# Attention kernel for one core: each block's row maxima found and spread by VectorE instead of VectorE and TensorE

## What was changed

VectorE transposes squares of 32 by 32 only. The new `find_max` transposes `top` in squares, so that each partition holds for each of the 8 groups of 32 queries the values of 32 keys; it reduces them, moves the results of the four quadrants of partitions into the first, reduces again, and copies the result to the other three quadrants. `spread_max` transposes a broadcast of it into PSUM. `spread` has two halves now, for even and odd blocks. The copy of the maxima into `tops` is done with four small copies in `row_max`. TensorE's four transposes per block go, as does the identity. VectorE does the whole of `find_max` and `spread_max` in slot 7 of a block, where before it waited in slot 0 of the next for `turned`.

```diff
-            def turn_top(c):
-                pe.wait_ge(top_steps, TOPS * (c + 1))
-                for t in range(QT):
-                    last = nc.tensor.transpose(turned[:, P * t:P * (t + 1)], top[:, P * t:P * (t + 1)], ident[:])
-                last.then_inc(top_turned, 1)
-
-            def spread_max(c):
-                pe.wait_ge(max_found, c + 1)
-                if c > 0:
-                    pe.wait_ge(shifted, GB * c)
-                for t in range(QT):
-                    own = tops[:, c % 2, t, 0:1].broadcast_to([P, P])
-                    last = nc.tensor.transpose(spread[:, P * t:P * (t + 1)], own, ident[:])
-                last.then_inc(max_spread, 1)
...
             for t in range(LAG_PV, NG):
                 scores(t)
-                if t % GB == 0:
-                    turn_top(t // GB - 1)
-                    weigh(t - LAG_PV, 0, GK // 2)
-                    spread_max(t // GB - 1)
-                    weigh(t - LAG_PV, GK // 2, GK).then_inc(pv_done, 1)
-                else:
-                    weigh_all(t - LAG_PV)
...
+                weigh_all(t - LAG_PV)
...
             def find_max(c):
+                dve.wait_ge(top_steps, TOPS * (c + 1))
+                nc.vector.transpose(top[:, QB:2 * QB], top[:, 0:QB]).then_inc(top_turned, 1)
                 dve.wait_ge(top_turned, c + 1)
-                nc.vector.tensor_reduce(tops[:, c % 2, :, 0], turned[:, 0:QB].rearrange("p (t k) -> p t k", t=QT),
-                                        AX, ALU.max).then_inc(max_found, 1)
+                nc.vector.tensor_reduce(quads[:, 0], top[:, QB:2 * QB].rearrange("p (b k) -> p b k", k=SQ),
+                                        AX, ALU.max).then_inc(quads_made, 1)
+                dve.wait_ge(quads_made, c + 1)
+                for a in range(1, NQ):
+                    nc.vector.tensor_copy(quads[0:SQ, a], quads[SQ * a:SQ * (a + 1), 0]).then_inc(quads_moved, 1)
+                dve.wait_ge(quads_moved, (NQ - 1) * (c + 1))
+                nc.vector.tensor_reduce(peak[0:SQ], quads[0:SQ].rearrange("p a b -> p b a"), AX, ALU.max).then_inc(max_found, 1)
+                dve.wait_ge(max_found, c + 1)
+                for a in range(1, NQ):
+                    nc.vector.tensor_copy(peak[SQ * a:SQ * (a + 1)], peak[0:SQ]).then_inc(peak_moved, 1)
+
+            def spread_max(c):
+                dve.wait_ge(peak_moved, (NQ - 1) * (c + 1))
+                if c > 1:
+                    dve.wait_ge(shifted, GB * (c - 1))
+                nc.vector.transpose(spread[:, QB * (c % 2):QB * (c % 2 + 1)].rearrange("p (b k) -> p b k", k=SQ),
+                                    peak[:].unsqueeze(2).broadcast_to([P, QB // SQ, SQ])).then_inc(max_spread, 1)
...
             def row_max(e):
                 at = tops[:, e % 2]
+                for a in range(NQ):
+                    own = slice(SQ * a, SQ * (a + 1))
+                    nc.vector.tensor_copy(at[own, :, 0], peak[own].rearrange("p (t n) -> p n t", n=NQ)[:, a]).then_inc(tops_full, 1)
...
                 if t == GB:
                     mask_scores(t)
-                    find_max(0)
                     shift_scores(0)
...
-                if i == 0 and t > 0:
-                    find_max(t // GB - 1)
                 if t == NG - 1:
                     shift_scores(t - GB)
                 mask_scores(t)
                 if i == GB - 1:
                     running_max(t)
                     fold_max(t // GB)
+                    find_max(t // GB)
...
                 if 2 * GB <= t < NG - 1:
                     shift_scores(t - GB)
+                if i == GB - 1:
+                    spread_max(t // GB)
```

More of the change, by code:

```diff
@@ L45 @@
 MASKED = -1e9
+SQ = 32
+NQ = P // SQ
 EPS = 1e-5
@@ L79, in build @@
         blv = sb("blv", [P, D], FP32)
-        ident = sb("ident", [P, P], FP32)
         one = sb("one", [P, 4], FP32)
@@ L90, in build, with prologue @@
         prologue_ends = prologue(
-            nc, sb, pb, sem, xT, mxT, w, mask, q_dram, e_dram, k_hi, k_lo, v_hi, v_lo, g_val, blv, ident, one, consts,
+            nc, sb, pb, sem, xT, mxT, w, mask, q_dram, e_dram, k_hi, k_lo, v_hi, v_lo, g_val, blv, one, consts,
             q_raw, q_in, mask_in, q_loaded, q_hi_done, q_split, mask_loaded)
         attention(
-            nc, sb, pb, sem, x, mx, mask, out, q_dram, e_dram, k_hi, k_lo, v_hi, v_lo, g_val, blv, ident, one, consts,
+            nc, sb, pb, sem, x, mx, mask, out, q_dram, e_dram, k_hi, k_lo, v_hi, v_lo, g_val, blv, one, consts,
             q_raw, q_in, mask_in, q_loaded, q_hi_done, q_split, mask_loaded, *prologue_ends)
-def prologue(nc, sb, pb, sem, xT, mxT, w, mask, q_dram, e_dram, k_hi, k_lo, v_hi, v_lo, g_val, blv, ident, one, consts,
+def prologue(nc, sb, pb, sem, xT, mxT, w, mask, q_dram, e_dram, k_hi, k_lo, v_hi, v_lo, g_val, blv, one, consts,
              q_raw, q_in, mask_in, q_loaded, q_hi_done, q_split, mask_loaded):
@@ L326, in prologue_gpsimd @@
             nc.gpsimd.memset(g_val[:, D:OW], 1.0).then_inc(tidy, 1)
[L327 to L330, removed]
         def prologue_vector(dve):
             nc.vector.memset(zeros[:], 0.0).then_inc(zeros_made, 1)
-            dve.wait_ge(tidy, 7)
+            dve.wait_ge(tidy, 5)
             nc.vector.tensor_copy(v_hi[:, :, D:VW], one[:, 0:2].unsqueeze(1).broadcast_to([P, KT, 2])).then_inc(tidy, 1)
@@ L527, in prologue, with attention @@
     return first, last_stores, m_lo_done, q_taken, e_done
-def attention(nc, sb, pb, sem, x, mx, mask, out, q_dram, e_dram, k_hi, k_lo, v_hi, v_lo, g_val, blv, ident, one, consts,
+def attention(nc, sb, pb, sem, x, mx, mask, out, q_dram, e_dram, k_hi, k_lo, v_hi, v_lo, g_val, blv, one, consts,
               q_raw, q_in, mask_in, q_loaded, q_hi_done, q_split, mask_loaded, first, last_stores, m_lo_done, q_taken, e_done):
@@ L545, in attention @@
     top = sb("top", [P, GW], FP32)
+    quads = sb("quads", [P, NQ, QB // SQ], FP32)
+    peak = sb("peak", [P, QB // SQ], FP32)
     total = sb("total", [P, QT, OW], FP32)
@@ L566, in attention @@
     o_ps = pb("o_ps", [P, QT, 512])
-    turned = pb("turned", [P, 512])
     spread = pb("spread", [P, 512])
@@ L572, in attention @@
     slot_filled, masked, shifted = sem("slot_filled"), sem("masked"), sem("shifted")
-    top_steps, top_turned, max_found, max_spread = sem("top_steps"), sem("top_turned"), sem("max_found"), sem("max_spread")
+    top_steps, max_found, max_spread = sem("top_steps"), sem("max_found"), sem("max_spread")
+    top_turned, quads_made, quads_moved, peak_moved = sem("top_turned"), sem("quads_made"), sem("quads_moved"), sem("peak_moved")
     exp_done, hi_ready = sem("exp_done"), sem("hi_ready")
@@ L745, in _ @@
                 scores(t)
[L746 to L749, removed]
+            scores(GB + 1)
             for t in range(LAG_PV, NG):
                 scores(t)
-                if t % GB == 0:
-                    turn_top(t // GB - 1)
-                    weigh(t - LAG_PV, 0, GK // 2)
-                    spread_max(t // GB - 1)
-                    weigh(t - LAG_PV, GK // 2, GK).then_inc(pv_done, 1)
-                else:
-                    weigh_all(t - LAG_PV)
[L760 to L765, removed]
+                weigh_all(t - LAG_PV)
+            for p in range(NG - LAG_PV, NG - 2):
                 weigh_all(p)
@@ L802, in find_max @@
             def find_max(c):
+                dve.wait_ge(top_steps, TOPS * (c + 1))
+                nc.vector.transpose(top[:, QB:2 * QB], top[:, 0:QB]).then_inc(top_turned, 1)
                 dve.wait_ge(top_turned, c + 1)
-                nc.vector.tensor_reduce(tops[:, c % 2, :, 0], turned[:, 0:QB].rearrange("p (t k) -> p t k", t=QT),
-                                        AX, ALU.max).then_inc(max_found, 1)
+                nc.vector.tensor_reduce(quads[:, 0], top[:, QB:2 * QB].rearrange("p (b k) -> p b k", k=SQ),
[14 more added lines that the diff above has]
+                                    peak[:].unsqueeze(2).broadcast_to([P, QB // SQ, SQ])).then_inc(max_spread, 1)
             def shift_columns(g, at, done):
                 s = ring[:, g % RING, at].rearrange("p (k q) -> p k q", q=QB)
-                m = spread[:, 0:QB].unsqueeze(1).broadcast_to([P, (at.stop - at.start) // QB, QB])
+                m = spread[:, QB * (g // GB % 2):QB * (g // GB % 2 + 1)].unsqueeze(1).broadcast_to([P, (at.stop - at.start) // QB, QB])
                 nc.vector.tensor_tensor(s, s, m, ALU.subtract).then_inc(done, 1)
@@ L842, in row_max @@
                 nc.vector.tensor_copy(at[:, :, 1:3], own_values(e)[:, :, 0:ES]).then_inc(tops_full, 1)
-                dve.wait_ge(tops_full, e + 1)
-                dve.wait_ge(max_found, e + 1)
+                dve.wait_ge(tops_full, (NQ + 1) * (e + 1))
                 if e > 0:
@@ L968, in _ @@
             g = GB * LB
-            find_max(LB)
             shift_scores(g)
```

## The computation

```python
lQ = masked_x @ Wlq                       # 4096 x 256
lK = x @ Wlk
lV = x @ Wlv + blv
local_scores = lQ @ lK.T / 16             # 4096 x 4096
local_scores = where(adj, local_scores, -1e9)
max_score = maximum(max(local_scores, axis=1), maximum(global_scores, es))
le = exp(local_scores - max_score)
ge = exp(global_scores - max_score)       # one column
ee = exp(es - max_score)                  # one column
denom = sum(le) + ge + ee
res = le / denom @ lV + ge / denom * gV + ee / denom * eV
out = layernorm(x + maximum(res, masked_x))
```

## The kernel as it stood

| | before |
|---|---|
| median of 3 runs | 834.16 us |
| the profiled execution | 833.69 us, span 832.0 us |
| PE (matmul) busy | 821.0 us, 99%, 6726 instructions |
| DVE (VectorE) busy | 674.4 us, 81%, 823 instructions |
| ACT (ScalarE) busy | 366.8 us, 44% |
| POOL (GpSimd) busy | 304.9 us, 37% |
| granted TensorE clock, mean | 0.997 |
| TensorE idle in all, the six waits named in its list | 2.4 us |

### Its profile

How to read it: one execution, slowest core, us unless ns; L and a number is a source line. 1 busy time by engine, 2 the same in 40 slices (tenths; PEclk the granted TensorE clock), 3 DMA queues, 4 the chain that set the end, 5 groups by cost and what they waited for, 6 DMA issues and landing times. The chain is left out here.

```text
span 832.0 us, 16114 instructions
## 1 busy us (share of the span) xinstructions
PE 821.0 (99%) x6726; PEld 813.4 (98%) x6726; DVE 674.4 (81%) x823; ACT 366.8 (44%) x466; POOL 304.9 (37%) x246
## 2 busy tenths in 40 slices
PE   9999999999999999999999999999999999999996
PEld 8999999999999999999999999999999999999995
DVE  6754898697888888787878788787979788787988
ACT  6533044353444434444443444434444444434473
POOL 0001325343543435343443434443434434353311
PEclk9999999999999999999999999999999999999998
DMA  8487221111112121112121120212111120211120
GB/s 289 127 266 263 58 60 37 46 51 58 53 54 56 42 58 35 59 51 65 46 64 52 45 64 21 58 55 62 52 59 51 45 65 29 68 40 45 46 64 25
DMA packets 50085, 57.89 MB, mean 70 GB/s; under 512 B 4576, under 2 KB 40032, under 8 KB 50016
## 3 DMA queue, kind: packets, MB, share of 16 engines
q1 hardware_dynamic: 49744, 56.64, 22.4%
q10 hardware_dynamic: 272, 0.26, 0.1%
HBM read 44.24 MB, written 12.65 MB: 68 GB/s over the span
## 5 line engine op out<-in xcount | busy, mean ns | idle before, releaser
L695 PE MATMUL s_ps<-q_in,k_hi 128*128 128x256 f32 x2048 | 373.2, 282 | 0.0
L695 PEld LDWEIGHTS s_ps<-q_in,k_hi 128*128 128x128 f32 x2048 | 315.4, 188 | 0.0
L695 PE MATMUL s_ps<-q_in,k_lo 128*128 128x256 f32 x1024 | 288.3, 282 | 0.0
L1088 POOL MEMSET ring<- 128x1024 f32 x128 | 121.9, 956 | 430.4 <-PE o_ps L737 352.5
L735 PE MATMUL o_ps<-v_hi,p_hi 128*128 128x258 f32 x960 | 273.7, 285 | 0.6 <-POOL p_lo L1096 0.4
L737 PE MATMUL o_ps<-v_hi,p_lo 128*128 128x258 f32 x960 | 270.8, 282 | 0.0
L736 PE MATMUL o_ps<-v_lo,p_hi 128*128 128x256 f32 x960 | 269.8, 281 | 0.0
L1024 ACT ACTIVATE ring<-ring 128x1024 f32<-128x1024 f32 x126 | 133.7, 1061 | 294.4 <-DVE ring L810 294.4
L780 DVE COPY_PREDICATED ring<-mask_in,s_ps 128x1024 f32<-128x1024 uint8 x128 | 170.7, 1334 | 96.8 <-PE s_ps L695 96.8
L695 PEld LDWEIGHTS s_ps<-q_in,k_lo 128*128 128x128 f32 x1024 | 193.0, 189 | 0.0
L735 PEld LDWEIGHTS o_ps<-v_hi,p_hi 128*128 128x128 f32 x960 | 181.5, 189 | 1.1 <-POOL p_lo L1096 0.6
(11 more groups left out here) (143 smaller groups left out, 632.5 us busy)
## 6 DMA issues: line engine op xcount, KB each, us to landing
mask_in<-in_mask SPq DMA_DIRECT2D x128, 128.0 KB, 2.2
self_values<-e_out SPq DMA_DIRECT2D x16, 260.0 KB, 2.7
stage<-in_mxT SPq DMA_DIRECT2D x8, 512.0 KB, 4.4
queries<-q_out SPq DMA_DIRECT2D x16, 256.0 KB, 3.2
q_raw<-queries SPq DMA_DIRECT2D x16, 256.0 KB, 3.2
e_in<-self_values SPq DMA_DIRECT2D x15, 260.0 KB, 2.8
mx_in<-in_mx SPq DMA_DIRECT2D x15, 256.0 KB, 2.8
y_rows<-in_x SPq DMA_DIRECT2D x15, 256.0 KB, 2.8
```

What stands on the lines that cost most here:

```text
L695: last = nc.tensor.matmul(s_ps[:, j % 2, QB * k:QB * (k + 1)], a[:, c, at], q_in[:, b % 2, h, c], start=(n == 0), stop=(n == len(steps) - 1))
L1088: nc.gpsimd.memset(ring[:, slot], MASKED).then_inc(slot_filled, 1)
```

## Forecast, written ahead of the run

The prediction took TensorE to bound the kernel, with VectorE delivering in time: 834.2 - 6.0 (fourteen middle blocks) + 1.2 (first block) + 0.5 (last block) = 829.9 us, between 827.8 and 832.6.

## Measured

Slower: a run takes 0.68% more time than it did.

The changed kernel takes 839.99 us (median of 4 runs, 839.43 to 841.5) against 834.15 us before (834.03 to 834.32): a ratio of 1.0068, with a 95% interval of 1.0056 to 1.0081. It is slower by 5.8 us. The profiled execution took 839.47 us, with a span of 837.7 us (832.0 before) and a mean granted clock of 0.998 (0.997 before).

A forecast was written before the change was run, and what follows sets the result against it.

The forecast's parts named there:

- TensorE bounds the kernel: Whole run: TensorE is busy 99% of the span, so whatever leaves its stream shortens the run if VectorE delivers in time.
- four transposes cost 0.43 us per block: Fourteen middle blocks: a pair of transposes costs about 0.22 us, a block's 0.43 us, so removing them gives 6.0 us.
- VectorE's slack covers the new work: Middle blocks: next mask some 0.8 us later, covered by 1.96 us of slack, also with TensorE 0.43 us earlier.
- small copies 0.1 us each: New search on VectorE: six small copies, 0.18 us alone, about 0.1 us where independent ones follow each other.
- The ends: First and last block: no gain; TensorE starts about 1.2 us later in the first, about 0.5 us more in the last.
- The way to the other side: Square transposes at 1.5 us each: low part some 1.4 us late per block, about 850 us; chance of slower 0.06.

## Afterwards

### Why the prediction was wrong

The prediction said 829.9 us, 4.3 us faster; measured were 5.8 us slower. The main cause: the low part that TensorE needs after the end of a block comes 0.53 us too late in each middle block but one, because the new search for the maxima on VectorE needs 1.68 us more than before where 1.2 us were free. With the six small copies that join and return the quadrants' maxima left out (what is spread are then the maxima of a quarter of the keys), the kernel took 830.05 us.

**TensorE bounds the kernel, and four transposes cost 0.43 us per block: right for the kernel before.** Without those six copies a middle block took 45.88 us against 46.34 before, 0.46 us less. TensorE in the changed kernel runs at this rate only where VectorE is in time, in one of the 13 middle blocks.

**VectorE's slack covers the new work: this step failed, and it is the main cause.** The prediction let the chain on VectorE grow by 0.8 us per block against a slack of 1.96 us. In 12 of the 13 middle blocks a block takes 46.42 us instead of 45.88. TensorE waits for the low part that VectorE makes behind the search for the maxima, and its next weight load comes 0.53 us late, more than the transposes cost. With the transposes put back as work that nobody needs the block stayed at 46.43 us: they only filled the wait. Three sizes were wrong.

- The slack was read as 1.96 us, from VectorE's wait for the scores. But that wait ends when the last scores have come out. In the kernel before TensorE loaded the next weights, for which it needs the low part, about 0.3 us earlier (431.27 us against a mask at 431.59). The low part ended at 429.63 us, so the slack was 1.64 us, and 1.2 with the transposes gone.
- The chain from a block's last mask to the low part grew from 9.96 us (419.67 to 429.63) to 11.64 us (421.76 to 433.40), by 1.68 us where 0.8 were forecast. 1.28 us are plain work. The forecast gave small copies 0.1 us each where independent ones follow each other, which none of its rows shows; they take 0.18 us each also in a row of three (0.55 us), which is 0.3 us more for the six.
- The other 0.40 us were in no term: the last running maximum took 1.62 us instead of 1.23. The four new small copies of the maxima into `tops`, ahead of the mask before the last, delay VectorE's work and with it what GpSimd subtracts: its subtraction began 0.49 us before the block's last mask instead of 1.04 us, and so reached into the running maximum, and the two do not run side by side. Four such copies alone, put into the kernel before, did the same (1.57 us).

1.68 us needed against 1.2 there makes 0.5 us late, which is the loss seen. Without the hold-up 0.1 us is left: with the four copies moved three slots earlier and written as reductions over one element, which GpSimd's subtraction beside them did not hold up, the running maximum took 1.23 us, a block 46.03 us and the kernel 835.63 us. So the longer chain and the hold-up each took a part, and either one shortened brings most of the middle blocks' gain back.

**The ends lose 1.7 us: right in kind, too small.** The start lost 1.6 us (forecast 1.2). Another 0.5 us lies before the first mark, where kernels with the same instructions differ by as much. The end lost 3.1 us (forecast 0.5): 0.5 us before the last mask, mostly by the four copies (0.4 us with them alone in the kernel before), 1.8 us from that mask to the first shift, and 0.8 us behind it, which no run separates. Of the 1.8 us, 1.1 are the three joining copies, which took 1.67 us instead of 0.55 while GpSimd subtracted; done as reductions they took 0.52 us at the same place.

**The way to the other side was wrong.** The prediction's strongest way to a slower kernel was a slow square transpose, 1.5 us each. It took 0.45 us at 128x256, in SBUF and into PSUM alike. The kernel got slower by the length of the chain and by GpSimd, which stood in no sentence of the prediction.

The Trainium skill, page "SBUF — State Buffer", section "Who interferes with whom", says that a VectorE instruction with two inputs in SBUF, or a copy in a mode that uses both ports, cannot run beside a GpSimd instruction that reads SBUF; the one issued second waits for the other's end, and `tensor_reduce` is never held. The traces agree: where one started beside GpSimd's subtraction, a running maximum took 1.60 to 2.63 us in the changed kernel instead of 1.22, and four small copies took 2.89 us instead of 0.73, while four reductions of the same data took 0.67 us.

### What to carry to other kernels

Before work is moved to VectorE, lay GpSimd's rows beside the place: as here, a copy or an instruction with two SBUF inputs can cost the rest of a GpSimd subtraction, and the delay moves later instructions onto the next one. A small move across partitions that must stand beside GpSimd's work is better done as a reduction over one element (0.67 us against 2.89 us here). And the slack of a chain is counted to the moment when the bounding engine loads what it needs, not to the next event seen on the engine that delivers.

### What the runs showed of the hardware

- A hold-up goes both ways and can dwarf the work: in the kernel before with four more small copies, an instruction on 128x2 elements took 2.33 us instead of 0.15. Masks (`copy_predicated` from PSUM), shifts with one operand in PSUM, square transposes and reductions showed the same times beside GpSimd's subtraction as without it: 1.33 to 1.35 us, 1.20 to 1.22 us, 0.45 us (one case) and 0.42 us (one case) in the changed kernel. In the other direction, two of GpSimd's subtractions in the kernel before took 3.50 and 2.88 us instead of 2.40; a running maximum began together with the first and was under way as the second began.
- In the kernel whose four copies into `tops` were moved and written as reductions (835.63 us), TensorE waited 0.79 and then 1.79 us in the last block, and afterwards the granted clock fell to its lower level (1.2 GHz) for about 3 us, although the engine was busy again. The windows of that kernel (stretch, its length, busy time and instructions of PE, PEld, DVE, ACT, POOL, granted clock, DMA share, GB/s):

```profile
795.00:800.00 5.00, 3.21 (x25) 3.00 (x26) 4.52 (x12) 3.17 (x6) 0.00 (x0) 1.00 0.35 106
800.00:805.00 5.00, 5.00 (x30) 5.00 (x31) 4.53 (x6) 3.59 (x5) 0.00 (x0) 0.66 0.18 56
805.00:810.00 5.00, 5.00 (x44) 5.00 (x42) 4.62 (x11) 4.33 (x6) 0.00 (x0) 1.00 0.00 0
```

In 5 us busy throughout it made 30 products, where 44 were made in the next 5 us. The changed kernel had waits of 0.90 and 1.80 us at the same place and kept its clock in the profiled execution, so which waits bring this on is open. Two of its four executions had a mean granted clock of 0.998 and took 839.4 and 839.5 us, the other two 0.994 and 0.995 with 841.5 and 840.5 us.
